# Storing the last chunk of an eight-core gating kernel in one transfer

## The edit

The last chunk's second piece is scaled in one instruction of 1,024 columns and its mean is added in one of 1,024. The chunk is stored with one transfer of 1 MB, whose rows are the 8 KB of a partition, once both pieces are ready; its first piece has no store of its own. `gain_done` and `scaled` are counted once for the piece.

```diff
             def store_end():
-                sp.wait_ge(out_ready, readies(END, 0))
-                sp.dma_start(out_v[B - 1, :, 0, LAST], chunk(END)[:, 0]).then_inc(stored_end, 16)
-                for k in range(BLOCKS):
-                    sp.wait_ge(out_ready, readies(END, 1, k))
-                    sp.dma_start(out_v[B - 1, :, 1, LAST, cols(k)], chunk(END)[:, 1, cols(k)]).then_inc(stored_end, 16)
+
+                sp.wait_ge(out_ready, readies(END, 1))
+                sp.dma_start(out_v[B - 1, :, :, LAST], chunk(END)).then_inc(stored_end, 16)
...
-            sp.wait_ge(stored_end, 16 * (1 + BLOCKS))
+            sp.wait_ge(stored_end, 16)
...
                 for n in range(PIECES):
-                    if g == END and n:
-                        for k in range(BLOCKS):
-                            act.wait_ge(scaled, PIECES * g + n + 1 + k)
-                            xs = chunk(g)[:, n, cols(k)]
-                            nc.scalar.activation(xs, xs, ACT.Identity, bias=bias).then_inc(out_ready, 1)
-                    else:
-                        act.wait_ge(scaled, PIECES * g + n + 1)
-                        xs = chunk(g)[:, n]
-                        nc.scalar.activation(xs, xs, ACT.Identity, bias=bias).then_inc(out_ready, 1)
+                    act.wait_ge(scaled, PIECES * g + n + 1)
+                    xs = chunk(g)[:, n]
+                    nc.scalar.activation(xs, xs, ACT.Identity, bias=bias).then_inc(out_ready, 1)
...
-                if q == PIECES * B * CH - 1:
-                    for k in range(BLOCKS):
-                        dve.wait_ge(gain_done, q + 1 + k)
-                        xs = chunk(g)[:, n, cols(k)]
-                        nc.vector.scalar_tensor_tensor(out=xs, in0=xs, scalar=m, in1=ps_w[:, n, k],
-                                                       op0=ALU.subtract, op1=ALU.mult).then_inc(scaled, 1)
-                    return
...
-                    if k == BLOCKS - 1 or q == PIECES * B * CH - 1:
-                        last.then_inc(gain_done, 1)
+                last.then_inc(gain_done, 1)
```

More of the change, by code:

```diff
@@ L283, in copies, with readies @@
             return n + 1 if g == 0 else g + 2
-        def readies(g, n, k=0):
-            return n + 1 if g == 0 else g + 2 if g < END else g + 2 + n + (n and k)
+        def readies(g, n):
+            return n + 1 if g == 0 else g + 2 if g < END else g + 2 + n
         def store(eng, g):
```

## What the kernel has to compute

```python
def conv_ref(z, w1, b1, w2, b2, wf, bf, wf2, bf2):       # z = group-normed x
    zt = se_branch(mean(z, axis=2), w1, b1, w2, b2)      # squeeze, relu, excite, sigmoid
    zf = se_branch(mean(z, axis=3), w1, b1, w2, b2)
    out = einsum('bctf,oc->botf', zf[:, :, :, None] * zt[:, :, None, :], wf) + bf
    dcomp = where(out > THRESHOLDS, out, 0.0)            # 23 thresholds
    gain = einsum('bktf,ck->bctf', dcomp, wf2) + bf2
    return gain * z
x = x + conv_ref(_gn(x), ...)                            # x: 16 x 64 x 256 x 256 float32
```

## The kernel as it stood

| | before |
|---|---|
| time, median of 2 runs | 221.07 us (220.93 to 221.21) |
| the profiled execution | 220.89 us, span of its slowest core 219.1 us |
| spans of the 8 cores | 214.2 to 219.1 us |
| busy: PE, DVE, ACT, POOL | 78%, 83%, 57%, 46% of the span |
| DMA over the span | 309 GB/s |
| last ACT instruction ends | 211.69 us |
| wait of SyncE for the last store (L340) | 5.0 us |

### Profiler output for the unedited kernel

How to read it: one execution, slowest core, us unless ns; L and a number is a source line. 1 busy time by engine, 2 the same in 40 slices (tenths; PEclk the granted TensorE clock), 3 DMA queues, 4 the chain that set the end, 5 groups by cost and what they waited for, 6 DMA issues and landing times.

```text
span 219.1 us, 2964 instructions; the slowest of 8 cores (214.2 to 219.1 us)
## 1 busy us (share of the span) xinstructions
PE 170.1 (78%) x1060; PEld 89.3 (41%) x1060; DVE 181.5 (83%) x238; ACT 125.5 (57%) x142; POOL 100.9 (46%) x113
## 2 busy tenths in 40 slices
PE   0577655766696799898899987899999999999700
PEld 0333332332253455455555544535444444444200
DVE  0448777978749998899999998999999999999930
ACT  2000000000006488998889888468899999999760
POOL 0000000000013388786878658424887787786600
PEclk9999999999769999999999999999999999999975
DMA  6999999999999998999999999954678778688797
GB/s 167 247 339 337 346 329 343 346 347 283 381 322 343 343 352 230 260 366 305 356 338 332 317 343 220 398 220 191 283 298 351 296 307 359 274 331 353 293 364 138
DMA packets 10238, 67.62 MB, mean 309 GB/s; under 512 B 1264, under 2 KB 1264, under 8 KB 2544
## 3 DMA queue, kind: packets, MB, share of 16 engines
q1 hardware_dynamic: 8784, 58.72, 76.5%
q10 hardware_dynamic: 1440, 8.71, 12.4%
HBM read 33.88 MB, written 33.55 MB: 308 GB/s over the span
## 4 chain that ended last, share of the span: by engine, by line
DMA 37%; ACT 18%; PE 16%; DVE 14%; issue 7%; POOL 2%; ACTq 1%; SPq 1%
DMA ring<-x 31%; ACT ring L444 9%; DVE ring L610 7%; PE ps_w L727 6%; DMA out<-ring 6%; PE ps_s L714 5%; ACT dcomp L431 5%; ACT ps_h L408 3%; POOL dcomp L354 2%; DVE bn L501 2%; DVE maskb L589 2%; PE ps_w L662 2%; DVE bn L513 2%; ACTq L294 1%; PE ps_f L662 1%
## 5 line engine op out<-in xcount | busy, mean ns | idle before, releaser
L354 POOL TENSOR_TENSOR dcomp<-dcomp,maskb 128x512 f32<-128x512 f32 x62 | 70.6, 1160 | 28.9 <-DVE maskb L589 28.9
L501 DVE BATCH_NORM_STATS2 bn<-ring 128x6 f32<-128x512 f32 x96 | 61.0, 690 | 20.0 <-DMA ring<-x 19.8
L727 PE MATMUL ps_w<-dcomp,wout 64*128 64x512 f32 x256 | 68.1, 614 | 9.7 <-DVE ring L605 3.3
L444 ACT ACTIVATE ring<-ring,small 128x2048 f32<-128x2048 f32 x30 | 60.0, 2000 | 8.0 <-DVE ring L610 6.5
L610 DVE SCALAR_TENSOR_TENSOR ring<-ring,small,ps_w 128x1024 f32<-128x1024 f32 x47 | 59.6, 1275 | 2.0 <-PE ps_w L727 1.4
L662 PE MATMUL ps_w<-ring,par 128*64 128x256 f32 x256 | 36.9, 436 | 25.0 <-DMA ring<-x 17.0
L431 ACT ACTIVATE dcomp<-ps_s,par 128x1024 f32<-128x1024 f32 x31 | 36.9, 1190 | 4.1 <-PE ps_s L714 3.6
L727 PEld LDWEIGHTS ps_w<-dcomp,wout 64*128 64x128 f32 x256 | 23.8, 186 | 35.5 <-POOL dcomp L354 19.3
L714 PE MATMUL ps_s<-gates,wide 64*128 64x256 f32 x256 | 35.2, 390 | 2.8 <-ACT gates L424 0.7
L662 PEld LDWEIGHTS ps_w<-ring,par 128*64 128x64 f32 x256 | 18.8, 154 | 41.5 <-DMA ring<-x 24.8
L714 PEld LDWEIGHTS ps_s<-gates,wide 64*128 64x128 f32 x256 | 25.2, 186 | 22.9 <-issue 19.1
(11 more groups left out here) (59 smaller groups left out, 47.0 us busy)
## 6 DMA issues: line engine op xcount, KB each, us to landing
ring<-x SPq DMA_DIRECT2D x30, 1024.0 KB, 12.7
out<-ring SPq DMA_DIRECT2D x22, 1024.0 KB, 3.9
out<-ring ACTq DMA_DIRECT2D x8, 1024.0 KB, 12.0
ring<-x SPq DMA_DIRECT2D x4, 512.0 KB, 12.6
out<-ring SPq DMA_DIRECT2D x3, 512.0 KB, 5.8
out<-ring SPq DMA_DIRECT2D x2, 256.0 KB, 6.7
par<-packed ACTq DMA_DIRECT2D x1, 283.5 KB, 11.7
par<-packed ACTq DMA_DIRECT2D x1, 32.0 KB, 7.2
```

Source lines behind the costliest of these rows:

```text
L354: nc.gpsimd.tensor_tensor(d, d, maskb[:, g % MASKS, n], ALU.mult).then_inc(compared, 1)
L444: nc.scalar.activation(chunk(g), chunk(g), ACT.Identity, bias=bias).then_inc(out_ready, 1)
L501: last = nc.vector.bn_stats(bn[:, row:row + 2].rearrange("p r m -> p (r m)"), ring[:, g % RING, n, k].rearrange("p (r f) -> p f r", r=EVEN))
L727: last = nc.tensor.matmul(ps_w[:, n, k], wout[rows, b], dcomp[rows, g % COPIES, n], start=True, stop=True)
```

## Measured

Run time went down by 0.67%.

The changed kernel takes 219.53 us (median of 19 runs, 218.28 to 220.92) against 221.2 us of the kernel before (18 runs, 220.06 to 223.55). The ratio is 0.9933, with a 95% interval of 0.9910 to 0.9956: about 1.5 us less, between 1.0 and 2.0.

What follows compares the result with a forecast made beforehand. Stores, not an engine, set the end: 211.6 + 0.1 + 4.1 = 215.8, plus 0.5 is 216.3, 2.8 us sooner; less 0.5 lost, net about 2.3, so 221.07 becomes 218.8 us, 217.5 to 221.0 in 8 cases of 10.

Steps and rivals of the forecast that it cites:

- the stores set the end, and no engine: End of core 7: ScalarE finishes at 211.69 us, the last 256 KB store lands at 218.6, the span is 219.1.
- merging the instructions brings almost nothing: Last chunk's second piece: its mean takes 1.13 us in one instruction instead of 1.32 in two; chunk ready at 211.5 to 211.6.
- a 1 MB store lands 4.1 us after its issue, with 0.5 us more for the store ahead of it and for other cores: Last chunk's store: 4.1 us from issue to landing, plus an estimated 0.5 us lost to chunk 30's store and other cores.
- the net of 2.3 us on core 7 is the net of the kernel: Whole launch: the net of about 2.3 us from core 7's rows is taken off 221.07, giving 218.8.
- the low rate is the price of rows of 2 KB and 4 KB: Last microseconds of stores: 110 to 288 GB/s, mean 182, against about 386 before, read as due to the short rows.
- The rival, that the low rate belongs to the end and all cores draining, whatever the rows: Final drain: 1 MB at 182 GB/s takes 5.8 us, launch about 221.5 us; no chance of its own given.

## Afterwards

### Why the prediction was right in its way and too large in its size

It forecast 218.8 us, in a range of 217.5 to 221.0, and a saving of 2.3 us. The kernel takes 219.53, and the saving is 1.5 us (ratio 0.9933, interval 0.9910 to 0.9956).

The main cause of the gain: the last 1 MB of output now leaves as one contiguous block of HBM. Stored in three parts, each of which wrote 2 or 4 KB of every 8, its packets (the runs of bytes that a DMA engine moves one by one) stretched on most of the cores: the last 1 MB took 3.1 to 5.1 us on the DMA engines before and takes 2.7 to 2.9 after. The mean time from ScalarE's last instruction to the end of a core fell from 6.36 to 5.33 us. With the store alone changed to one of 1 MB, and the arithmetic left as it was, the kernel took 0.9951 of its time before; with the changed kernel's store split into two of 2 KB rows with gaps it took 1.0000, all gain lost. The slow rate is there with a single store's rows moving: on core 7 of the kernel before, 103 packets of 4 KB by themselves went at 229 GB/s, on core 0 at 402.

- **That the stores set the end, and no engine: right.** ScalarE ended 5.4 to 7.4 us ahead of its core before and 5.0 to 5.7 after.
- **That merging the instructions brings almost nothing: right.** ScalarE's part of the last chunk went from 2.36 to 2.17 us, 0.19 us.
- **That a 1 MB store lands 4.1 us after its issue, with 0.5 us more for the store ahead of it and for other cores: right in size.** It took 4.6 on core 7, as the sum had it, and 4.5 to 5.2 us by core, 4.8 in the mean. Which of the two reasons the 0.5 us belong to, no run tells.
- **That the net of 2.3 us on core 7 is the net of the kernel: the step that failed.** On core 7 the time from ScalarE's end to the core's end went from 7.41 to 5.07 us, 2.34 less. But core 7 had the slowest drain of the eight. Cores 0, 3 and 4, whose ScalarE ended last (212.75 to 213.47 us against 211.69), had 5.43 to 5.78 and had little to lose. Their spans were 218.9, 218.2 and 218.8 us, close behind the 219.1 of core 7. Take from each core's span its own gain (its tail before less its tail after, and 0.19), and core 0 is last at 218.2: an estimate of 0.9 us for that execution, where core 7 alone promises 2.5. The mean over the cores is 1.03, with 0.19 of ScalarE 1.2 us. The time of the launch is that of whichever core is last, so it gets something between the least and the most of the cores; measured are 1.5, interval 1.0 to 2.0. Looking at a second core's end before summing would have shown this.
- **That the low rate is the price of rows of 2 KB and 4 KB: wrong in the cause, though the removal of those rows did remove it.** One contiguous store of 1 MB cut into 512 packets of 2 KB ran at 86 to 88 ns a packet (2,048 B in 86 ns is 24 GB/s an engine, against 26 for 8 KB in 316 ns) and kept the gain, 0.9951 (the last chunk of its output held other values, as half of its source was another place). Packets as short, but written with gaps in HBM, took up to 143 ns and lost it. Length costs some 8%, gaps on some cores over 60%.
- **The rival, that the low rate belongs to the end and all cores draining, whatever the rows: fell.** All cores still drain at the end after the change, and the rate there is 359 to 454 GB/s on core 7. That other cores' traffic has a part in it where rows leave gaps is not ruled out.

A second reading suggested itself from the page of before, that SyncE's 1.07 and 1.30 us for issuing the 256 KB stores held up the last of them. With ScalarE issuing the last block's store at once, in 0.34 us, the kernel took 1.0022 of the time before (0.9989 to 1.0056), and the store still landed 7.1 us after its issue on core 4. The likely reason, not tested by itself: the DMA engines were still busy with the stores ahead of it.

The Trainium skill, DMA: Bandwidth & Descriptors, section Rules for kernel authors, says to coalesce many small transfers into one large one; by that rule, the trace agrees (three stores: mean 6.36 us from ScalarE's end to the core's end, one: 5.33), though one store cut into packets of 2 KB kept the gain (0.9951), so what cost here was the gaps. The same page, section Latency and other measured facts, reports slow copies where the rows of a tile lie far apart at large powers of two (207 GB/s at 512 KiB, 164 at 2 MiB, 214 with the pitch padded), and advises to pad the pitch or to lay tiles out contiguously. Here the rows lay only 4 and 8 KB apart; the advice to lay them out contiguously held (1.0000 with gaps, 0.9951 without).

Left open: what makes the packets stretch on one core and not on the next. With two 2 KB-row stores the cores ranged from 5.21 to 7.09 us. The worst cores often came as neighbours (6 and 7 before; 4 and 5 with the store by ScalarE, at 7.62 and 7.70; 0 and 1 with 2 KB rows, at 7.09 and 6.87), which would fit two cores that write with gaps to the same memory at the same moment. The Trainium skill, HBM Reference, section Specifications (TRN2), says that the two cores of a pair share their memory's bandwidth. No run here took the neighbour away, so this is argued and not shown. One thing in the traces fits it: in each of the four kernels that store with gaps, the core whose ScalarE ended last, counted from its own start, had a short end (5.43 before, where the shortest was the same; 4.96 with two pieces as they are ready, 5.33 with the store by ScalarE, 5.21 with 2 KB rows, each the shortest of its eight). Against it stands the core that was second to last with the store by ScalarE, which had 7.62. The core that is last stores when the others may be done; the traces do not share one clock, so this too stays open.

### What to carry to other kernels

When a store ends a kernel, try it as one that writes a whole contiguous block of HBM over all partitions, even if it must wait 1 us for its last part. Here, cutting it for an earlier start gave back more than it won by the traces (two pieces as they were ready: a mean end of 6.10 us after the last instruction, one store: 5.33); the times, 0.9975 and 0.9933 of the kernel before, have intervals that overlap. Judge a drain by the rate in its last slices, and by several cores: the core whose end is slowest is not always the one whose work ends last. And ask of a short row whether it is its length or the gap behind it that costs; a source walked in short rows with a contiguous destination tells them apart.

### What the runs showed of the hardware that was not expected

- Packets of 2 KB into a contiguous megabyte cost almost as little a byte as packets of 8 KB: four of 86 ns are 344 ns for 8 KB, where one packet of 8 KB took 316 to 324.
- Gaps in SBUF, on the reading side, cost little: that contiguous store read 2 KB of every 4 KB of a partition, and its packets took 86 to 88 ns on all cores, short rows and gaps together some 8% above the 8 KB rows.
- SyncE is held differently long by stores of 128 partitions: 0.33 us for 1 MB in 8 KB rows, 0.63 us for 1 MB in 2 KB packets, 1.02 to 1.30 us for one block of 256 KB. Issued by ScalarE, such a block took 0.34 us, and with SyncE's issue so out of the way of the last store nothing was won (1.0022).
- Two stores of 64 partitions each, contiguous and with 8 KB rows, were the slowest in the mean: 1 MB in 4.7 us on every core, 8 KB packets at 406 to 409 ns in the mean, of which 44 to 48 on each core took 610 to 645 ns, twice the usual 300 to 340. The Trainium skill, DMA: Bandwidth & Descriptors, section Rules for kernel authors, says of two transfers to disjoint halves of the partitions not to bother, since they share the same engines; by that rule, the trace agrees, with 6.87 us from ScalarE's end to the core's end against 5.33 for one store.
